# Products with silu: weights streamed past a 32-column silu in four column strips, the rows turned back on the chip

## The edit

silu is kept in a tile padded with zeros from 4 to 32 columns and becomes the stationary operand; the weights are the moving one. In the modulation, each of the four vectors of a layer (288 columns) has its own strip of 32 columns of the array, and so its own 32 partitions of one result bank. The result has rows on partitions, so VectorE copies the bank to SBUF (`keep_mod_rows`), TensorE turns it by multiplying with the identity (`mod_turned`), and VectorE adds the bias in three instructions. In L0 this is done for two vectors at a time, in L2 and L3 for all four at once.

In the skew, each of eight products has four strips of 128 columns; four products fill a bank, and VectorE adds the bias to it twice (`skewed(0)`, `skewed(1)`, in gaps of turns 4 and 6) instead of once. The rows are stored to a scratch tensor in DRAM by four transfers and come back as the 64 x 4 x 64 matrix by one, where half of the matrix was moved from SBUF to SBUF before. The bias tensor is laid out to match on the host.

```diff
...
-    gaps[6, 1] = ("skewed", 0)
+    gaps[4, 1], gaps[6, 1] = ("skewed", 0), ("skewed", 1)
...
-        silu = sb("silu", [CH, NC3, B])
+        silu_wide = sb("silu_wide", [CH, NC3, HP])
+        silu = silu_wide[:, :, 0:B]
...
-            sp.dma_start(A[:, :, D // 2:D], skew_up[D:P, :].rearrange("p (b n) -> p b n", b=B)).then_inc(s_skew_in, 16)
+            for b in range(B):
+                sp.dma_start(scratch[b].rearrange("(i s n) -> s i n", s=B, n=P),
+                             v_skew[b:P:HP, :].rearrange("p (i n) -> p i n", n=P)).then_inc(s_skew_out, 16)
+            sp.wait_ge(s_skew_out, 16 * B)
+            sp.dma_start(A[:, :, :], scratch.rearrange("b (i j) -> i b j", j=D)).then_inc(s_skew_in, 16)
...
-            def mods(l, half, bank):
-
+            def keep_mod_rows(l, kinds, bank):
+
+                rows = slice(HP * kinds[0], HP * (kinds[-1] + 1))
                 if l < 2:
-                    dve.wait_ge(s_mod_mm, 2 * l + half + 1)
+                    dve.wait_ge(s_mod_mm, 4 * l + kinds[0] + 1)
                 else:
-                    bank = filled(dve, 2, "MODS", half)[:, 0:2 * NC3 * B]
...
+                    bank = filled(dve, 2, "MODS", 0)
+                v.tensor_copy(mod_rows[rows, :], bank[rows, 0:C]).then_inc(s_modrow, 1)
...
+            def mods(l, kinds, bank):
...
+                for k in range(NC3):
+                    turned = bank[:, k * P + HP * k0:k * P + HP * (k0 + n)].rearrange("p (i b) -> p i b", b=HP)[:, :, 0:B]
+                    bias = mod_bias[:, l, :].rearrange("p (i k) -> p i k", k=NC3)[:, k0:k0 + n, k].unsqueeze(2).to_broadcast([P, n, B])
+                    v.tensor_tensor(modT[:, l, k0:k0 + n, k, :], turned, bias, ALU.add).then_inc(s_modstep, 1)
...
-            def skewed():
+            def skewed(h):
 
                 dve.wait_ge(s_skew_b, 16)
-                dve.wait_ge(s_skew_mm, 8)
-                half = D // 2
-                for p, dst in ((slice(0, D), A[:, :, 0:half]), (slice(D, P), skew_up[D:P, :].rearrange("p (b n) -> p b n", b=B))):
-                    v.tensor_tensor(dst, psT[p, 0:half * B].rearrange("p (n b) -> p b n", b=B),
-                                    b_skew[p, :].unsqueeze(1).to_broadcast([D, B, half]), ALU.add).then_inc(s_skew_v, 1)
+                dve.wait_ge(s_skew_mm, 4 * (h + 1))
+                cols = slice(h * 512, (h + 1) * 512)
+                v.tensor_tensor(v_skew[:, cols], psT, b_skew[:, cols], ALU.add).then_inc(s_skew_v, 1)
...
-            def mods(l, half, bank):
+            def mod_products(l, kinds, bank):
+
                 w = mod_weights(l)[0]
...
-                for i in range(2):
-                    for f, r, k in ((0, 0, P), (P, 0, P), *((2 * P, RS * j, RS) for j in range(P // RS))):
-                        o = (i * NC3 + f // P) * B
-                        col = (2 * half + i) * C + f
-                        for c in range(NC3):
-                            last = mmul(bank[r:r + k, o:o + B], w[:, c, col:col + k], silu[:, c, :], start=(c == 0), stop=(c == NC3 - 1))
-                last.then_inc(s_mod_mm if l < 2 else bank_filled(2, "MODS", half), 1)
+                for c in range(NC3):
+                    for i in kinds:
+                        last = mmul(bank[HP * i:HP * (i + 1), 0:C], silu_wide[:, c, :], w[:, c, i * C:(i + 1) * C],
+                                    start=(c == 0), stop=(c == NC3 - 1))
+                return last
+
+            def mod_turned(l, kinds, bank, copied):
+
+                rows = slice(HP * kinds[0], HP * (kinds[-1] + 1))
+                pe.wait_ge(s_modrow, copied)
+                for k in range(2):
+                    nc.tensor.transpose(bank[:, k * P + rows.start:k * P + rows.stop], mod_rows[rows, k * P:(k + 1) * P], eye[rows, rows])
+                for r in range(0, P, RS):
+                    last = mmul(bank[r:r + RS, 2 * P + rows.start:2 * P + rows.stop], mod_rows[rows, 2 * P:C], eye[rows, rows],
+                                start=True, stop=True)
+                return last
 
             def skew_product(i):
 
                 pe.wait_ge(s_skew_w[i % 2], 16 * (i // 2 + 1))
-                for k in range(4):
-                    for c in range(NC3):
-                        last = mmul(psT[:, (4 * i + k) * B:(4 * i + k + 1) * B], w_skew[i % 2][:, c, k * P:(k + 1) * P], silu[:, c, :],
+                if i >= 4:
+                    pe.wait_ge(s_skew_v, 1)
+                o = i % 4 * P
+                for c in range(NC3):
+                    for k in range(4):
+                        last = mmul(psT[HP * k:HP * (k + 1), o:o + P], silu_wide[:, c, :], w_skew[i % 2][:, c, k * P:(k + 1) * P],
                                     start=(c == 0), stop=(c == NC3 - 1))
                 last.then_inc(s_skew_mm, 1)
...
-                        mods(0, 1, psM[:, 1, 0:2 * NC3 * B])
+                        mod_turned(0, (2, 3), psM[:, 1, :], 2).then_inc(s_mod_mm, 1)
...
-                if b == 1 and gap in (5, 6):
-                    mods(2, gap - 5, None)
+                if b == 1 and gap == 5:
+                    mod_products(2, (0, 1, 2, 3), open_bank(2, "MODS", 0)).then_inc(bank_filled(2, "MODS", 0), 1)
+                if b == 1 and gap == 6:
+                    mod_turned(2, (0, 1, 2, 3), open_bank(2, "MODS", 1), 4).then_inc(bank_filled(2, "MODS", 1), 1)
...
```

More of the change, by code:

```diff
@@ L342, in build @@
         w_skew = [lin(NC3 * 512, p=CH).rearrange("p (c n) -> p c n", c=NC3) for _ in range(2)]
-        b_skew = lin(D // 2, p=P)
-        skew_up = lin(B * D // 2, p=P)
+        b_skew = lin(D * D // B, p=P)
+        v_skew = lin(D * D // B, p=P)
+        assert lin_at[0] <= A_OT + 4 * C * NC3 * 4
+        mod_rows = at(A_OT + 4 * C * NC3 * 4, C)
         w_rot = lin(B * C).rearrange("p (b n) -> p b n", b=B)
@@ L363, in hid_bank @@
             return psS[:, m % 4, :] if m < 8 else psM[:, 0, :]
+        scratch = nc.dram_tensor("skew_scratch", [B, D * D], F32, kind="Internal").ap()
         gate_rows = [nc.dram_tensor(f"gate_rows{l}", [B, 2 * C], F32, kind="Internal").ap() for l in range(3)]
@@ L383, in build @@
         s_skew_b = sem("skew_bias_loaded")
-        s_skew_in = sem("skew_moved")
+        s_skew_out = sem("skew_stored")
+        s_skew_in = sem("skew_loaded")
+        s_modrow = sem("mod_rows_copied")
         s_lin = sem("rotation_inputs_loaded")
@@ L486, in filled @@
             return psX[i % 2]
-        def mod_bank(half):
-            o = 512 - 2 * NC3 * B * (2 - half)
-            return psO[:, o:o + 2 * NC3 * B]
         def expert_count(e):
@@ L745, in _ @@
             nc.gpsimd.memset(consts[:, TB:2 * TB], EPS)
+            nc.gpsimd.memset(silu_wide[:, :, :], 0.0)
             nc.gpsimd.memset(half[:, :], 0.5)
@@ L1321, in attention @@
                             remainder(l, 0, c)
-                        mods(0, 1, psM[:, 1, 0:2 * NC3 * B])
+                        keep_mod_rows(0, (2, 3), psM[:, 0, :])
+                        mods(0, (2, 3), psM[:, 1, :])
                     for t in range(TB):
@@ L1362, in mlp_out @@
                 v.tensor_tensor(xt, xt, tmp[:, t % 2, :], ALU.add).then_inc(x2_ready.sem, 1)
-            def mods(l, half, bank):
+            def keep_mod_rows(l, kinds, bank):
+                rows = slice(HP * kinds[0], HP * (kinds[-1] + 1))
                 if l < 2:
-                    dve.wait_ge(s_mod_mm, 2 * l + half + 1)
+                    dve.wait_ge(s_mod_mm, 4 * l + kinds[0] + 1)
                 else:
-                    bank = filled(dve, 2, "MODS", half)[:, 0:2 * NC3 * B]
[L1370 to L1374, removed]
-                if l == 2:
-                    dve.sem_inc(bank_free(2, "MODS", half), 1)
-                scale = modT[:, l, 2 * half + 1, :, :]
-                v.tensor_scalar(scale, scale, 1.0, None, ALU.add).then_inc(s_mod, 1)
+                    bank = filled(dve, 2, "MODS", 0)
+                v.tensor_copy(mod_rows[rows, :], bank[rows, 0:C]).then_inc(s_modrow, 1)
+                if l == 2:
+                    dve.wait_ge(s_modrow, 4)
+                    dve.sem_inc(bank_free(2, "MODS", 0), 1)
@@ new lines, in mods @@
+            def mods(l, kinds, bank):
+                k0, n = kinds[0], len(kinds)
+                step = l + 2 if l else 1 + k0 // 2
+                if l < 2:
+                    dve.wait_ge(s_mod_mm, 4 * l + k0 + 2)
+                else:
+                    bank = filled(dve, 2, "MODS", 1)
+                for k in range(NC3):
+                    turned = bank[:, k * P + HP * k0:k * P + HP * (k0 + n)].rearrange("p (i b) -> p i b", b=HP)[:, :, 0:B]
+                    bias = mod_bias[:, l, :].rearrange("p (i k) -> p i k", k=NC3)[:, k0:k0 + n, k].unsqueeze(2).to_broadcast([P, n, B])
+                    v.tensor_tensor(modT[:, l, k0:k0 + n, k, :], turned, bias, ALU.add).then_inc(s_modstep, 1)
+                dve.wait_ge(s_modstep, NC3 * step)
+                if l == 2:
+                    dve.sem_inc(bank_free(2, "MODS", 1), 1)
```

(55 more changed lines are left out.)

## The computation

```python
mod = jax.nn.silu(c) @ w_adaln + b_adaln               # L0, L2, L3: 4 x 288 times 288 x 1728
sh_msa, sc_msa, g_msa, sh_mlp, sc_mlp, g_mlp = jnp.split(mod, 6, axis=-1)
...
v = jax.nn.silu(cond) @ W.T + b                         # L1: 4 x 288 times 288 x 2016
A = A.at[:, iu, ju].set(v).at[:, ju, iu].set(-v)        # skew, 64 x 64 for each of 4
R = expm(A)
z = x @ U                                               # U from the QR of P
x = x + (z @ R - z) @ U.T
```

## The kernel as it stood

| | before |
|---|---|
| time, median of 3 (lowest to highest) | 2301.22 us (2290.88 to 2305.18) |
| profiled execution: time / span | 2304.24 us / 2302.4 us |
| TensorE matmul busy | 2121.3 us, 92% |
| TensorE weight load busy (beside matmuls) | 1084.4 us, 47% |
| VectorE busy | 1088.1 us, 47% |
| ScalarE busy | 706.7 us, 31% |
| granted TensorE clock, mean | 0.952 |
| chain of waits: TensorE / VectorE / DMA | 76% / 7% / 6% |

### Its profile

How to read it: one execution, slowest core, us unless ns; L and a number is a source line. 1 busy time by engine, 2 the same in 40 slices (tenths; PEclk the granted TensorE clock), 3 DMA queues, 4 the chain that set the end, 5 groups by cost and what they waited for, 6 DMA issues and landing times.

```text
span 2302.4 us, 28354 instructions
## 1 busy us (share of the span) xinstructions
PE 2121.3 (92%) x10520; PEld 1084.4 (47%) x10520; DVE 1088.1 (47%) x3072; ACT 706.7 (31%) x1244; POOL 302.0 (13%) x383
## 2 busy tenths in 40 slices
PE   6889999999999999999976879789999899999999
PEld 4223333566666565566543324233565433333555
DVE  2666664235556552332245665665211566666101
ACT  1354555111001100110111444556111255556221
POOL 2112211000001110000023222221101012121100
PEclk9899999999999999999996989999989899999999
DMA  6244331301200100100003323231203034341000
GB/s 196 72 117 141 93 105 36 118 11 31 71 1 2 50 1 1 41 1 1 1 1 108 99 76 113 86 108 53 79 1 108 1 119 134 89 134 54 11 21 21
DMA packets 138968, 144.07 MB, mean 63 GB/s; under 512 B 23007, under 2 KB 125379, under 8 KB 137679
## 3 DMA queue, kind: packets, MB, share of 16 engines
q1 hardware_dynamic: 138111, 141.67, 20.4%
q10 hardware_dynamic: 720, 0.59, 0.1%
HBM read 95.86 MB, written 45.25 MB: 61 GB/s over the span
## 4 chain that ended last, share of the span: by engine, by line
PE 76%; DVE 7%; DMA 6%; issue 5%; ACT 2%; POOL 1%; SPq 1%; ACTq 0%; DVEq 0%; POOLq 0%
PE ps L2134 19%; PE ps L2101 17%; PE ps L1914 6%; PE ps L1890 5%; PE ps L1899 5%; PE ps L1924 4%; DVE mx L1126 4%; PE ps L1832 3%; PE ps L2108 3%; PE ps L1806 2%; DMA q_parts<-arena 2%; DMA arena<-arena 2%; DMA arena<-q_parts 2%; PE ps L2047 1%; PE ps L1762 1%
## 5 line engine op out<-in xcount | busy, mean ns | idle before, releaser
L1126 DVE TENSOR_REDUCE mx<-ps 128x1 f32<-128x512 f32 x768 | 502.8, 684 | 304.4 <-PE ps L1890 301.8
L969 ACT ACTIVATE arena<-ps 128x512 f32<-128x512 f32 x768 | 430.7, 600 | 459.5 <-PE ps L1899 457.0
L1890 PE MATMUL ps<-arena 108*128 108x512 bf16 x768 | 309.9, 407 | 57.3 <-DVE mx L1126 37.8
L1899 PE MATMUL ps<-arena 111*128 111x512 bf16 x768 | 300.2, 397 | 26.8 <-DMA arena<-arena 12.9
L2134 PE MATMUL ps<-w_a,arena 128*128 128x288 f32 x1152 | 290.1, 411 | 0.2 <-PE ps L1784 0.2
L2101 PE MATMUL ps<-h2T,w_a 128*128 128x512 f32 x576 | 273.2, 614 | 2.8 <-issue 2.3
L2134 PEld LDWEIGHTS ps<-w_a,arena 128*128 128x128 f32 x1152 | 218.2, 192 | 63.6 <-issue 5.0
L1914 PE MATMUL ps<-arena 128*32 128x512 f32 x1536 | 215.3, 634 | 2.1 <-ACT arena L969 2.1
L1039 ACT ACTIVATE arena<-ps,w_a 128x512 f32<-128x512 f32 x144 | 88.4, 688 | 401.6 <-PE ps L2108 401.5
L1899 PEld LDWEIGHTS ps<-arena 111*128 111x128 bf16 x768 | 74.7, 99 | 245.0 <-ACT arena L969 114.4
L1890 PEld LDWEIGHTS ps<-arena 108*128 108x128 bf16 x768 | 75.6, 99 | 206.1 <-DVE mx L1126 152.1
(11 more groups left out here) (210 smaller groups left out, 1991.6 us busy)
## 6 DMA issues: line engine op xcount, KB each, us to landing
arena<-k_parts SPq DMA_DIRECT2D x48, 432.0 KB
arena<-q_parts SPq DMA_DIRECT2D x48, 432.0 KB
arena<-inverse_sums SPq DMA_DIRECT2D x48, 256.0 KB
q_parts<-arena SPq DMA_DIRECT2D x24, 384.0 KB, 2.9
k_parts<-arena SPq DMA_DIRECT2D x24, 384.0 KB, 3.5
q_parts<-arena SPq DMA_DIRECT2D x24, 256.0 KB, 3.6
k_parts<-arena SPq DMA_DIRECT2D x24, 256.0 KB, 3.6
arena<-in_w_skew SPq DMA_DIRECT2D x8, 576.0 KB, 4.4
```

The source lines that it names most:

```text
L969: nc.scalar.activation(pT[:, step % 2, j * N:(j + 1) * N], ps[:, k % 3, :], ACT.Exp, scale=SCALE).then_inc(exp_done, 1)
L1126: v.tensor_reduce(m[:, t * G + j:t * G + j + 1], psM[:, k % 2, :], AX_X, ALU.max).then_inc(max_done, 1)
L1890: mmul(psM[:, k % 2, :], qT[n % RING][0:KM, j, t * P:(t + 1) * P], kT[n % RING][0:KM, j, :], start=True, stop=True).then_inc(max_mm, 1)
L1899: mmul(ps[:, k % 3, :], kT[n % RING][0:KS, j, kb * P:(kb + 1) * P], qT[n % RING][0:KS, j, :], start=True, stop=True).then_inc(s_mm, 1)
```

## Timing with the edit

Run time went down by 2.4%.

The kernel takes 2246.03 us (median of 4 runs, 2240.88 to 2247.32) against 2296.68 us for the kernel before in the same session (2290.88 to 2305.18): a ratio of 0.976, 95% interval 0.9737 to 0.9783. It is faster by 2.4%. The profiled executions are 56.9 us apart in span (2302.4 to 2245.5 us).

The account below looks back on a forecast made before the run. The prediction took TensorE, busy 92% of the span, to bound the kernel. A net 38 us of TensorE's time (43 us less 5 us) plus 15 us of clock gave 2248 us, range 2222 to 2272 us.

Parts of the forecast that it names:

- 38 us of TensorE's time: Net gain on TensorE from silu's products: 43 us less work, with 5 us given back.
- 15 us of clock: Gain counted for a higher granted clock in the skew and later modulation, out of up to 25 us.
- the new instructions at 12 us: All of silu's products after the change: skew 4.5 us, modulation 5.1 us, turning rows back 2.4 us; before 55.4 us.
- 43: TensorE time in us saved on silu's instructions, from 55.4 us to 12 us, before anything is given back.
- the skew then costs 96 x 0.047 = 4.5 us: Skew's strip products of 128 moving columns, 0.047 us each by a row where 64 took 3.0 us.
- The modulation, counted by the same mistake at 5.1 us: 36 modulation products of 288 columns at 0.106 us, 12 of them with only two strips at twice that.
- 25 us from the granted clocks of the three stretches: Upper limit of clock gain in skew and later modulation if thin products lower it: 185 x 0.07 + 30 x 0.17 + 25 x 0.30.
- 185 us x 0.07 = 13.0 us: Skew stretch's part of the possible clock gain: 185 us at a granted clock of 0.93.
- The hand-overs: 5 us given back for new hand-overs to VectorE and back, and the first layer's second part possibly waiting for operands.
- The rival: TensorE waits for VectorE's copies and uncovered reflections, clock falls: 38 us given back, some 25 us lost, about 2326 us; slower 0.02.
- Store and reload of the skew matrix: Skew matrix's trip ends about a turn before it is needed, so nothing was counted for it.

## Looking back

### Why the prediction was right

**Main cause.** The change gains in two ways of about equal size, and both come from the products of silu with four moving columns. First, such products lowered TensorE's granted clock for the work around them: in the trace of before it fell to 1.2 GHz eight times in the skew stretch, each time within 2.0 us of the end of one of the eight skew products. With silu padded to 64 moving columns and nothing else changed, the clock of the skew stretch went from 0.93 to 1.00 and the kernel from 2304.43 to 2286.94 us, although the skew's own products took 22.7 us, 0.3 us more than before. Second, streaming the weights past four narrow strips at once takes TensorE 6.9 us for the skew instead of 22.4 us, and 1.66 us for a layer's modulation instead of 8.9 and 11.1 us (about 7.9 us had the clock not fallen). Without strips, but with the weights streaming, the kernel took 2279.25 us against 2303.68 us before, a ratio of 0.9899, where the whole change has 0.976.

**The forecast and its sum.** Forecast were 2248 us, by 38 us of TensorE's time and 15 us of clock; measured were 2246.03 us, which is 50.7 us less by the medians and 56.9 us less by the two profiled executions, split here. The sum fits better than its terms: one was too large and the other too small, and that they cancel is luck. In the three stretches that hold the skew and the two later modulations the kernel gains 28.1 + 10.1 + 13.1 = 51.3 us. Without strips the skew gains 13.0 us with its products as long as before: that is clock alone. The two modulations gain 6.1 + 9.1 = 15.2 us without strips. Their thin products took 8.91 + 11.12 us, part of it at 1.2 GHz; at 2.4 GHz half a layer's took 3.94 us, so all four halves would have taken about 15.8 us. Against that stand 2 x 5.99 us and turning the rows back at about 0.8 us each, so some 2 us of the 15.2 us is TensorE's own time and some 13 us is clock. By this estimate the clock is worth about 26 us and TensorE's own time about 25 us in these stretches, and the first layer adds 1.8 us. The 54.6 us that these stretches spent at 1.2 GHz before, and no longer after, agree: half of them is 27.3 us.

**TensorE's time, too large a gain.** The forecast put the new instructions at 12 us. They take 16.4 us, and turning the rows back about 3.4 us more (0.91 us twice and 0.8 us twice), so busy time falls by 35.6 us and not by 43. The step that failed is "the skew then costs 96 x 0.047 = 4.5 us": the price was per instruction of the trace, and one product is two instructions. At 192 the same rate would have given 9.0 us; measured were 6.9 us. The modulation, counted by the same mistake at 5.1 us, takes 9.5 us. Of the 35.6 us, moreover, 4.2 us are the clock's (8.91 + 11.12 against 15.8 us), which the forecast counted once here and once in its clock term, and some 3 us were given back in the first layer. That leaves 28 us, near the 25 + 1.8 us found above.

**The clock, too small a gain.** The forecast worked out 25 us from the granted clocks of the three stretches and counted 15 us, as it left open whether the thin products were the cause. In the skew they were: with silu padded to 64 columns the skew stretch became 13.2 us shorter, where 185 us x 0.07 = 13.0 us was the forecast. In the later modulation no run altered the moving columns alone. There the clock was low in both traces with thin products (before, and with the skew's silu padded) and at 1.00 in all four with streaming weights, and in all about 26 us came back. The Trainium skill, "TensorE: Matmul & The Clock Gate", Part 1, says that the throttled clock is the default and activity releases it. The closing table of the same page of the Trainium skill names idle gaps between matmuls as what to avoid. The traces show a case beside that: the profile has TensorE busy for 195.00 of 195 us at 0.93 with the thin products among its work, and for 168.00 of 168 us at 1.00 without them. The profile models the ends of matmuls, so it does not show whether the array itself stood idle while weights were loaded for four columns.

**The hand-overs.** The forecast gave back 5 us for copies to VectorE and for the second part of the first layer. That was the right place. The first layer's products and turning fell from 13.0 to 8.0 us, but of the 2.75 us that the first part won, 1.8 us remain when the value projection starts. TensorE waits 1.66 us there for the copy, since VectorE has the projections to finish first, and the 24 projection matmuls in front take 2.94 us at 0.5 of the clock instead of 1.64 us. With the skew alone put back, and so the same first layer, 4.5 us remained, so the 1.8 us are the figure of one execution. In the two later layers the products, the copy and the turning stand in two gaps of the MLP, and the windows show TensorE busy 42.00 of 42 us and 31.64 of 32 us.

**The rival.** The forecast's way to a slower kernel was that TensorE would wait for the reflections and for VectorE. It did not: no idle time stands in front of TensorE in the skew stretch (168.00 of 168 us busy). Store and reload of the skew matrix end at 675.4 us, 36 us before VectorE first reads it at 711.3 us; the forecast counted nothing for them.

**The strips.** The Trainium skill, "TensorEngine Tiling (Array Packing)", section Performance Considerations, advises for a moving operand of 32 columns to swap stationary and streaming operand and to use four column tiles. The traces agree, for a silu of 4 columns padded to 32, and show that swap and tiles do different things. The skew's products took 22.4 us before, 23.2 us swapped without strips, 12.7 us with strips taken one after the other, and 6.9 us with neighbouring products in different strips. Swapping alone saved the skew no time of its own and brought back the clock; four strips at once then took 0.30 of the time.

**Left open.** Another 3.8 us of the 56.9 us between the two profiled executions lie in other stages, mostly attention, where the granted clock differs from one execution to the next. With the skew undone and the modulation left changed, the clock of the skew stretch was 0.89 and not 0.93: 40.9 us at 1.2 GHz instead of 27.3 us. Why the same products cost more clock there is not shown, nor what about four moving columns lowers the clock.

### What to carry to other kernels

A product with a handful of moving columns costs more than its own time: it can lower TensorE's clock for the dense work around it, even where the profile shows TensorE never idle. Look at the granted clock of the stretch, and pad the moving operand as a quick test; padding from 4 to 64 columns cost 0.3 us here and gave back 13.2 us. To save TensorE's time as well, make the small operand stationary in several column strips, and order the products so that neighbours fall into different strips; and when pricing by a row, count instructions of the trace, not products of the source. A busy time measured at the lower clock already holds part of what the clock will give back; do not count it twice.

### What the runs showed of the hardware

- The granted clock was 0.93 over 195 us in which the profile shows TensorE busy throughout, with 192 instructions of four moving columns among 919. It fell to 1.2 GHz eight times, each time within 2.0 us of the end of one of the eight groups of 24. With 64 moving columns in the same 192 it stayed at 1.00.
- With 128 stationary columns loaded for each product, the time hardly followed the moving columns: 192 instructions took 22.4 us with 4, 22.7 us with 64 and 23.2 us with 128, and their weight loads were busy for 22.4 to 22.5 us.
- The same 72 instructions with four moving columns took 3.94 us at 2.4 GHz and 6.84 us at 1.2 GHz.
- Strips overlap even when the program takes them one after the other: 12.7 us instead of 23.2 us, with starts as close as 5 to 30 ns, where without strips they lie 111 or 112 ns apart.
